# Scan stage of a Mamba block with a mixture of experts: skip rows normalized between the gate halves, first residual of B and C one slot later

**Profiler page.** One profiled execution on the slowest core, in us unless ns is written; L12 is line 12 of the kernel. 1 busy time (PEld: TensorE's weight loads), 2 busy tenths in 40 slices (PEclk: granted clock), 3 DMA queues, 4 the chain that ended last, 5 costly groups with the idle time before them and its releaser, 6 DMA issues. The chain is left out here.

```text
span 1703.7 us, 27193 instructions
## 1 busy us (share of the span) xinstructions
PE 1422.9 (84%) x7023; PEld 825.4 (48%) x7023; DVE 1412.5 (83%) x2037; ACT 1083.5 (64%) x2195; POOL 1264.6 (74%) x1105
## 2 busy tenths in 40 slices
PE   3588889888888898888888888774399999999966
PEld 1233334333333343333333433332399989999932
DVE  3699999999999999999999989894277777777735
ACT  2765865866757667667576676655266666666635
POOL 3166688888888888888888878897477766667753
PEclk9699999999999999999999999987699999999989
DMA  6121222232323222323232223222444444444356
GB/s 75 58 75 59 91 90 102 86 119 78 111 84 108 92 102 86 116 80 111 82 105 98 100 86 104 81 79 94 126 128 126 132 126 130 129 129 125 108 229 265
DMA packets 120666, 183.33 MB, mean 108 GB/s; under 512 B 47603, under 2 KB 97407, under 8 KB 110278
## 3 DMA queue, kind: packets, MB, share of 16 engines
q1 hardware_dynamic: 95622, 133.56, 24.9%
q0 software_dynamic: 21440, 42.26, 7.3%
q10 hardware_dynamic: 3456, 5.79, 1.0%
HBM read 127.01 MB, written 56.47 MB: 108 GB/s over the span
## 5 line engine op out<-in xcount | busy, mean ns | idle before, releaser
L760 POOL TENSOR_TENSOR hc<-hs_wd,cs_bd 128x1024 f32<-128x1024 f32 x256 | 604.2, 2360 | 109.0 <-DVE hs_wd L941 67.6
L941 DVE TENSOR_TENSOR_SCAN hs_wd<-dA,pD 128x1024 f32<-128x1024 f32 x256 | 585.0, 2285 | 7.8
L1258 PE MATMUL pY<-hc,ident 128*128 128x512 f32 x1024 | 504.8, 611 | 2.8 <-POOL hc L760 2.0
L1505 POOL DMA_INDIRECT expert_out<-yo,xr x286 | 284.7, 995 | 132.2 <-issue 97.4
L930 DVE TENSOR_TENSOR pD<-du,pB 128x1024 f32<-128x1024 f32 x256 | 313.9, 1226 | 34.6 <-PE pB L1249 10.6
L1258 PEld LDWEIGHTS pY<-hc,ident 128*128 128x128 f32 x1024 | 197.4, 197 | 193.7 <-issue 175.8
L570 ACT ACTIVATE dA<-delta,a_neg 128x512 f32<-128x512 f32 x256 | 182.6, 713 | 136.8 <-DVE hs_wd L941 82.0
L822 POOL DMA_INDIRECT expert_rows<-rows,slu x224 | 226.7, 1012 | 51.5 <-issue 47.6
L1567 DVE TENSOR_SCALAR ut<-pU,bu 128x256 f32<-128x256 f32 x286 | 125.4, 479 | 121.0 <-PE pU L1635 120.7
L573 ACT ACTIVATE dA<-delta,a_neg 128x511 f32<-128x511 f32 x256 | 181.0, 707 | 0.0
L1651 PE MATMUL pO<-hs_wd,it 128*128 x1144 | 174.1, 288 | 0.0
(11 more groups left out here) (218 smaller groups left out, 2016.2 us busy)
## 6 DMA issues: line engine op xcount, KB each, us to landing
cs_bd<-c_rows SPq DMA_DIRECT2D x64, 1024.0 KB, 4.7
xr<-expert_rows SPq DMA_DIRECT2D x143, 194.0 KB, 2.5
yk<-expert_out SPq DMA_DIRECT2D x16, 1024.0 KB, 7.1
expert_out<-yo,xr POOLq DMA_INDIRECT x286
xa<-in_L_attn_x_dram SPq DMA_DIRECT2D x16, 256.0 KB, 2.9
xb<-in_L_attn_x_dram SPq DMA_DIRECT2D x16, 256.0 KB, 3.2
x_mid<-x1s SPq DMA_DIRECT2D x16, 256.0 KB, 2.5
xm<-x_mid SPq DMA_DIRECT2D x16, 256.0 KB
```

Of the source, the lines that this page charges most:

```text
L760: nc.gpsimd.tensor_tensor(hc[:, n % RING].rearrange("p (h l) -> p h l", h=HALF), hs[:, n % RING].rearrange("p (h l) -> p h l", h=HALF), cs ...
L941: nc.vector.tensor_tensor_scan(hs[:, n % RING], dA[:, n % RING], pD[:], 0.0, ALU.mult, ALU.add).then_inc(S["h_done"], 1)
L1258: last = mm(pY[:, h * L:(h + 1) * L], ident[:], hc[:, n % RING, h * L:(h + 1) * L], start=(n == 0), stop=(n == NS - 1))
L1505: nc.gpsimd.indirect_dma_start(yk_d, bass.IndirectOffsetOnAxis(ap=ids[:, u, sx, ID:ID + 1], axis=0), yo[:, u % 4, sx, :], None, bounds_che ...
```

**Starting point.**

| | before |
|---|---|
| Median of 3 runs | 1705.47 us (1705.09 to 1708.14) |
| Profiled execution | 1705.5 us, span 1703.7 us |
| VectorE busy | 1412.5 us (83%) |
| TensorE busy | 1422.9 us (84%) |
| ScalarE busy | 1083.5 us (64%) |
| GpSimd busy | 1264.6 us (74%) |
| Scan (L941), 256 of them | 2285 ns each, 585.0 us in all |
| Multiply by B (L930), 256 | 1226 ns each, 313.9 us in all |
| Spread of B (L1249), 256 | 401 ns each, 102.4 us in all |

**Computes.**

```python
h = layer_norm(x, norm_w, norm_b)
xs, res = split(h @ in_proj_w)              # 256 and 256 columns
xs = silu(causal_conv(xs, conv_w, conv_b))
xp = xs @ x_proj_w                          # dr (128), B (16), C (16)
delta = softplus(dr @ dt_proj_w + dt_proj_b)
# for each state n: s = exp(delta * A[:, n]) * s + delta * xs * B[n];  y += s * C[n]
y = (y + xs * D) * silu(res)
out = y @ out_proj_w + residual             # residual: the normalized rows ("skip")
x = x + norm(out)
x = x + norm(moe(norm(x)))
```

**Patch.** ScalarE normalizes the skip rows of the running batch in slot 6 instead of slot 7, between its copies of the two gate halves of the next batch. TensorE makes the first residual of B and C at the head of slot 10, behind the spread of B of that slot and ahead of the first half of the delta projection, instead of at the end of slot 9.

```diff
@@ ScalarE
                 elif slot == 6:
-                    pre_res(b, p, 0)
                     pre_res(b, p, 1)
...
                     if not early(b, 1):
                         post(b - 1, 1 - p, n)
-                    if n == 7:
+                    if not late(b, 1):
+                        if n == 6:
+                            pre_res(b + 1, 1 - p, 0)
+                            skip(b, p)
+                        pre(b + 1, 1 - p, n)
+                    elif n == 6:
                         skip(b, p)
-                    if not late(b, 1):
-                        pre(b + 1, 1 - p, n)
                     if not late(b, 2):
                         norm(b + 2, p, n)
...
             for slot in range(NS):
+                if slot == 6:
+                    pre_res(0, 0, 0)
                 pre(0, 0, slot)
@@ TensorE, first_of
                 elif pre and slot == 10:
+                    pre_less(b + 1, 1 - p, 0, S["hi_ready"], S["mid_ps"])
                     pre_dt(b + 1, 1 - p, 0)
@@ TensorE, second_of
                 elif pre and slot == 8:
                     pre_dr(b + 1, 1 - p)
-                elif pre and slot == 9:
-                    pre_less(b + 1, 1 - p, 0, S["hi_ready"], S["mid_ps"])
                 elif pre and slot == 10:
                     pre_less(b + 1, 1 - p, 1, S["mid_ready"], S["lo_ps"])
                     pre_dt(b + 1, 1 - p, 1)
```

**After the run.** The edit saved 1.4% of the run time.

The kernel took 1685.15 us (median of 4 runs, 1681.45 to 1688.29) against 1706.53 us before (4 runs, 1705.09 to 1708.14): 21.4 us less, ratio 0.9864, 95% interval 0.9844 to 0.9883. The profiled executions are 17.2 us apart (spans 1703.7 and 1686.5 us); the profiled one of after is the longest of its four.

The account below looks back on a forecast made before the run. The prediction took VectorE to bound the scan stage, with 10.6 us and 9.3 us of waits, 19.9 us in all; less about a quarter, 14.5 us off 1705.5 us gave 1691 us, range 1683 to 1703 us.

Parts of the forecast that it names:

- about 1.5 us sooner: On ScalarE, 1.63 us of skip work goes into 1.98 us idle, so SiLU, projections and high part come about 1.5 us sooner.
- The 1.9 us forecast for the whole chain: Earlier SiLU plus the spread of B together take some 1.9 us off a chain 1.10 us late at VectorE's multiply.
- The spread of B, 0.4 us: On TensorE, the spread of B, 0.4 us by the table, fills part of the wait for the high part.
- The multiply of the slot after waits 1.10 us: On VectorE, the multiply after the stretched residuals, delta projection and spread of B waits 1.10 us, read from one batch.
- VectorE's waits, 19.9 us: Scan stage: 10.6 us waiting for the spread of B plus 9.3 us for router logits, the most the change can win.
- a quarter comes off: About a quarter of the 19.9 us is deducted for batches with too short idle or new waits, leaving about 14.5 us.
- neither scan nor multiply would change: On VectorE in the scan stage, neither scan nor multiply gets shorter, so only the 19.9 us of waits can go.
- The way to the other side: TensorE's clock falls elsewhere for 4 us; multiply loses 1.10 us more in fourteen batches, about 1712 us; slower 0.07.

**Why the prediction was right, and where its sum was not.**

The forecast was 1691 us, with a range of 1683 to 1703 us; 1685.15 us were measured, 21.4 us less than before where 14.5 us less were forecast.

**The main cause.** The gain comes from ScalarE's 1.63 us of skip work being taken off the chain SiLU, projections, high part of B and C, residuals, delta projection, spread of B and logits, on which VectorE waited at the end. With the skip rows moved alone the kernel took 1692.9 us against 1707.57 us, 14.7 us less. With the skip work nearly left out and nothing moved it took 1695.15 us; with the residual moved and the skip rows in the new slot but behind the second gate half, 1703.82 us, close to the residual moved alone (1702.08 us). The traces follow: the high part of B and C was ready 10.84 us (median of 15 batches) after the start of the scan of state 8 before, 9.30 us with the skip rows moved alone, 9.41 us with their work nearly left out, and 10.67 us with the rows behind the second gate half. So it is the idle between the gate halves, not the slot, that pays.

**The SiLU, the projections and the high part come "about 1.5 us sooner".** This held. With both parts of the change the high part was ready 9.30 us (median) after the start of that scan, against 10.84 us before: 1.54 us. ScalarE's idle before the second gate copy went from 1.98 to 0.45 us in each of the 15. The 1.9 us forecast for the whole chain held too: the Abs of the softplus, right behind the delta projection, began 18.67 us (median) after it before and 16.63 us with the change.

**The spread of B, 0.4 us, fills a part of TensorE's wait instead of following it.** Right in kind, and half in size by the trace. With the residual moved alone the waits of a batch fell by 0.2 us (0.51 to 0.30 at full clock, 1.97 to 1.78 at a fallen one). The kernel took 1702.08 us, 5.5 us less, which is more than such waits give in fourteen batches; the rest is open. The two parts, 14.7 and 5.5 us, add up to 20.2 us; both together were 22.4 us below the same 1707.57 us.

**"The multiply of the slot after waits 1.10 us".** The prediction read this in one batch and took it for any. It was one kind of batch. TensorE's wait for the high part was there in all fourteen (24.8 us in all, 1.8 us at most), but the clock fell around it in seven only, and those seven held 16.5 of the 20.8 us of waits. The other seven lost 0.5 to 1.1 us each. The change doesn't remove the falls (7 of 14 after as well). It gives the chain a slack of some 1.5 us at full clock (2.0 us sooner, where it had been 0.5 us late), and a usual fall of 3 to 4 us now costs 0.4 to 0.9 us of waits instead of 1.7 to 3.1; a long one of some 7 us cost 2.2 us after, and 3.7 us before.

**VectorE's waits, 19.9 us, are the most that the change can win, and a quarter comes off.** This is the term that was mis-sized: 14.5 us forecast, 21.4 us measured, 20.0 to 26.6 us by the interval. So the bound itself did not hold. The waits themselves came out as forecast: 15.5 of 20.8 us gone, a quarter left, though not for the reasons given (idle too short, new waits) but in batches with a fallen clock. A fourteenth wait for the logits, 0.9 us at 1083 us, lay behind the stretch that the prediction added up. Missing above all was that VectorE's own work can get shorter too. The sum said that neither scan nor multiply would change, and they did not (2285 and 1226 ns in both), but the `delta` instruction fell from 33.3 to 31.2 us in 15. With it the scan stage of the two traces is accounted for: 9.3 us of waits for the spread, 6.2 us for the logits and 2.1 us of `delta` make 17.6 us. That the point forecast lay only 6 us off is in part luck, since the quarter taken off for batches that gain less happened to fit. The 4 us between the traces and the medians stay open: the traced execution of the changed kernel is the longest of its four, 1688.3 us against 1681.5 us for the shortest, and the shorter ones have no trace.

**The way to the other side** (the clock falls at a new place, and the multiply loses 1.10 us more in each of fourteen batches) did not come: no new wait of VectorE shows. Its price was also wrong as a sum: fourteen times 1.10 us is 15.4 us, which gives 1721 us and not the 1712 us named.

Also open is whether the moved residual makes long falls rarer. The trace with the skip rows alone has three of some 7 us in these batches, that with both parts has one, as has that of before, but each is a single execution.

**What to carry to other kernels.**

When an engine that runs in written order sits idle before an instruction, work from behind that instruction can cost nothing there, if it fits; here 1.63 us went into 1.98 us. Trying the same work on the other side of the instruction tells this apart from the mere change of slot (1703.82 us behind it, 1685.15 us ahead of it). The waits that went are what the end of the chain was late by, not the length of what moved, so look for the wait that the bounding engine has, and follow it back. And sum waits by batch, not by one batch: the clock's falls made two kinds of them, and slack in the chain took up a part of falls that the change did not prevent.

**What the runs showed of the hardware.**

VectorE's `delta` instruction takes as long as GpSimd's multiply beside it lets it. From the timeline, the kernel before with nothing on GpSimd, and then with its multiply running:

```profile
71.53 1.19 DVE L920 SCALAR_TENSOR_TENSOR delta<-zt,az 128x1024 f32<-128x1024 f32 x1
...
537.13 2.36 POOL L760 TENSOR_TENSOR hc<-hs_wd,cs_bd 128x1024 f32<-128x1024 f32 x1
...
538.30 2.29 DVE L920 SCALAR_TENSOR_TENSOR delta<-zt,az 128x1024 f32<-128x1024 f32 x1
```

And the kernel after, one timeline of each engine:

```profile
463.07 2.37 POOL L764 TENSOR_TENSOR hc<-hs_wd,cs_bd 128x1024 f32<-128x1024 f32 x1
...
464.71 1.83 DVE L924 SCALAR_TENSOR_TENSOR delta<-zt,az 128x1024 f32<-128x1024 f32 x1
```

GpSimd's multiply had 1.19 us left in the first pair and 0.73 us in the second, and the delta instruction took 1.10 us more than that in both. It is so in all 30 batches of the two traces that have such a pair, from 1.43 us (0.35 left) to 3.02 us (1.92 left). By these times it does not run slowly: it starts its work when GpSimd ends. The Trainium skill, page "SBUF — State Buffer", section "SBUF: two separate sides", says that the port pair shared by VectorE and GpSimd is an exclusive lock, held for a whole instruction, when VectorE reads two inputs from SBUF and GpSimd reads SBUF too; these traces agree, to 0.02 us: `delta` reads both inputs from SBUF, and so does GpSimd's multiply. The multiply by B, whose second input lies in PSUM, kept its 1.2 us beside the same GpSimd work. The 2.1 us come from where the delta instruction stands beside that multiply. In the seven batches whose wait for the logits is gone, five delta instructions are 0.43 to 1.09 us shorter than before, one is 0.74 us longer and one is the same; in the others they hardly changed. It is a by-product that the change did not aim at. That the vanished wait is what moved the instruction is argued from this and not shown by a run of its own: with the residual moved alone, two batches without the wait still took 2.27 and 2.34 us.

Between the scans of states 8 and 13 TensorE's clock fell to 0.50 in 7 of 14 batches, before and after, though its wait for the high part there shrank from 24.8 us in 14 waits to 8.9 us in 13. In these two traces shorter waits did not bring fewer falls.
